# Tensor product of a graph layer: the sixteen operand planes are summed by TensorE alone, with no folding adds on VectorE

## The edit

The folding adds on VectorE, and the semaphore by which TensorE waited for them, are taken out. TensorE sums all 16 planes in both steps of a pack. A plane takes two matmul instructions in the trace, as the operands are FP32.

```diff
-FOLDS = (3, 2) * PACKS
...
                     pe.wait_ge(sum_free, q + 1)
                     pe.wait_ge(prod_done, q * (3 * GROUPS) + 3 * GROUPS + 6)
-                    order = [j for j in range(FOLDS[s], JC) if not JC // 2 <= j < JC // 2 + FOLDS[s]]
-                    for n, j in enumerate(order):
-                        nc.tensor.matmul(into, ident[:, :], prod[r][:, :, j, :], start=(n == 0), stop=False)
-                    pe.wait_ge(prod_ready, q + 1)
-                    for j in range(FOLDS[s]):
-                        last_mm = nc.tensor.matmul(into, ident[:, :], prod[r][:, :, j, :], start=False, stop=(j == FOLDS[s] - 1))
+                    for j in range(JC):
+                        last_mm = nc.tensor.matmul(into, ident[:, :], prod[r][:, :, j, :], start=(j == 0), stop=(j == JC - 1))
                     last_mm.then_inc(sum_ready, 1)
...
-                def fold(i, j, s):
-
-                    q = i * (TURN * SPP) + j * SPP + s
-                    r = (j * SPP + s) % 2
-                    vec.wait_ge(prod_done, q * (3 * GROUPS) + 3 * GROUPS + 6)
-                    v.tensor_tensor(prod[r][:, :, 0:FOLDS[s], :], prod[r][:, :, 0:FOLDS[s], :], prod[r][:, :, JC // 2:JC // 2 + FOLDS[s], :], ALU.add).then_inc(prod_ready, 1)
...
                         products(i, j, 0, first)
-                        fold(i, j, 0)
                         products(i, j, 1, first)
-                        fold(i, j, 1)
```

More of the change, by code:

```diff
@@ L922, in tensor_product @@
         feat_free, frame_free, stored = sem("feat_free"), sem("frame_free4"), sem("stored4")
-        radial_ready, prod_done, prod_ready, sum_ready, sum_free = (sem(n) for n in (
-            "radial_ready", "prod_done", "prod_ready", "sum_ready", "sum_free"))
+        radial_ready, prod_done, sum_ready, sum_free = (sem(n) for n in (
+            "radial_ready", "prod_done", "sum_ready", "sum_free"))
         ops_copied, turned_ready, turned_copied, ops_free, flags_ready, red_free, scanned, run_copied = (sem(n) for n in (
```

## What the kernel has to compute

```python
def _L1_gnn_ref(features, abs_distances, rel_vec, edge_index, w1, b1, w2, b2):
    src, dst = (edge_index[0], edge_index[1])
    R = jax.nn.relu(abs_distances[:, None] @ w1 + b1) @ w2 + b2
    Y = spherical_harmonics(rel_vec)
    Fj = features[src]
    ...
                acc = acc + _NORM[i] * jnp.einsum('euv,ef,evi,ofi->euo', Rb[..., k], Yf, Fb, C)
    ...
    out = jnp.zeros((features.shape[0], msg.shape[1]), dtype=features.dtype)
    out = out.at[dst].add(msg)
    return out
h = jnp.maximum(_layernorm(x, axis=-1), 0.0)
x = x + _L0_gnn_ref(h, ...)
h = jnp.maximum(_layernorm(x, axis=-1), 0.0)
x = x + _L1_gnn_ref(h, edge_weight, edge_attr_3, edge_index, ...)
```

## Where the time went without the edit

| | |
|---|---|
| median of 3 runs | 8651.43 us (8650.74 to 8652.55) |
| profiled execution, its own time | 8656.37 us |
| its span in the profile | 8653.3 us |
| busy over the span: PE, DVE, ACT, POOL | 42%, 63%, 22%, 75% |
| granted TensorE clock over the span | 0.723 |

### Profiler output for the unedited kernel

How to read it: one execution, slowest core, us unless ns; L and a number is a source line. 1 busy time by engine, 2 the same in 40 slices (tenths; PEclk the granted TensorE clock), 3 DMA queues, 4 the chain that set the end, 5 groups by cost and what they waited for, 6 DMA issues and landing times. The chain is left out here.

```text
span 8653.3 us, 65301 instructions
## 1 busy us (share of the span) xinstructions
PE 3594.9 (42%) x15884; PEld 2451.3 (28%) x15884; DVE 5469.9 (63%) x8641; ACT 1869.9 (22%) x2288; POOL 6496.6 (75%) x6677
## 2 busy tenths in 40 slices
PE   1000000000000000000058888888888888888882
PEld 0000000000000000000035556555555555555561
DVE  3244433444334443344369989899999998999993
ACT  0133322333223332233101111111111111111110
POOL 7777777777777777777667777777777777777775
PEclk6555555555555555555579999999999999999996
DMA  7334444344433444334222222222222222222221
GB/s 301 91 108 113 112 123 112 108 113 114 124 109 108 113 115 123 108 108 115 62 56 68 68 68 66 66 66 68 70 67 66 68 71 66 66 67 67 70 66 29
DMA packets 417112, 797.23 MB, mean 92 GB/s; under 512 B 166622, under 2 KB 244174, under 8 KB 404798
## 3 DMA queue, kind: packets, MB, share of 16 engines
q1 hardware_dynamic: 152488, 491.52, 19.3%
q0 software_dynamic: 213216, 166.16, 9.4%
q10 hardware_dynamic: 51126, 136.22, 4.2%
HBM read 499.75 MB, written 293.61 MB: 92 GB/s over the span
## 5 line engine op out<-in xcount | busy, mean ns | idle before, releaser
L984 POOL DMA_INDIRECT feat<-scratch_h,src x3132 | 3131.4, 1000 | 974.6 <-issue 954.1
L534 POOL DMA_INDIRECT kv<-scratch_kv,src_i x3132 | 2961.2, 945 | 959.5 <-issue 959.5
L1220 DVE TENSOR_TENSOR prod<-psR,ops 128x384 f32<-128x384 f32 (+1 forms) x3132 | 1914.9, 681 | 119.9 <-PE psR L1000 46.5
L1011 PE MATMUL psS<-prod,ident 128*128 128x288 f32 x7656 | 1976.1, 415 | 0.0
L798 PE MATMUL psA<-ident,tail 128*36 128x128 f32 x3 | 0.8, 414 | 3928.8 <-DVEq L823 3928.8
L1011 PEld LDWEIGHTS psS<-prod,ident 128*128 128x128 f32 x7656 | 1498.3, 197 | 418.2 <-issue 13.4
L999 PE MATMUL psR<-whigh,stack 128*128 128x384 f16 x3132 | 1072.0, 343 | 567.1 <-DVE prod L1220 557.2
L798 PEld LDWEIGHTS psA<-ident,tail 128*36 128x36 f32 x3 | 0.3, 129 | 3928.9 <-DVEq L823 3928.9
L688 DVE TENSOR_TENSOR qk<-psQ,kv 128x1728 f32<-128x1728 f32 x58 | 113.5, 1958 | 1554.2 <-DMA kv<-scratch_kv,src_i 1554.2
L1000 PE MATMUL psR<-wlow,capped 128*128 128x384 f16 x3132 | 1070.8, 343 | 0.0
L1047 ACT ACTIVATE ops<-feat 128x144 f32<-128x144 f32 x174 | 56.2, 323 | 2612.7 <-DMA feat<-scratch_h,src 2612.7
(11 more groups left out here) (253 smaller groups left out, 4187.8 us busy)
## 6 DMA issues: line engine op xcount, KB each, us to landing
w_row<-in_wT SPq DMA_DIRECT2D x232, 432.0 KB
stack<-scratch_hid SPq DMA_DIRECT2D x174, 576.0 KB
scratch_state<-out ACTq DMA_DIRECT2D x58, 1080.0 KB
kv<-scratch_kv,src_i POOLq DMA_INDIRECT x3132
qin<-scratch_qexp SPq DMA_DIRECT2D x58, 864.0 KB, 8.5
scratch_hid<-high SPq DMA_DIRECT2D x232, 216.0 KB, 3.1
scratch_hid<-low SPq DMA_DIRECT2D x232, 216.0 KB, 3.7
feat<-scratch_h,src POOLq DMA_INDIRECT x3132
```

Of the source, the lines that this page charges most:

```text
L534: nc.gpsimd.indirect_dma_start(kv[b][:, t, :], None, a["kv"], bass.IndirectOffsetOnAxis(ap=src_i[b][:, t:t + 1].bitcast(U32), axis=0)).the ...
L984: nc.gpsimd.indirect_dma_start(feat[h][:, t, :], None, a["h2"], bass.IndirectOffsetOnAxis(ap=src_i[b][:, h * PACK + t:h * PACK + t + 1].bi ...
L1011: nc.tensor.matmul(into, ident[:, :], prod[r][:, :, j, :], start=(n == 0), stop=False)
L1220: v.tensor_tensor(to[:, :, :, lo:lo + n], psR[:, g % 2, :, frm:frm + n * JC].rearrange("p t (j u) -> p t j u", j=JC), ops[j % 2][:, ts, x ...
```

## Measured

Run time stayed within half a per cent, down by 0.14%.

| | before | changed |
|---|---|---|
| median of 40 runs | 8651.2 us (8642.1 to 8663.4) | 8639.8 us (8636.5 to 8642.7) |
| ratio | | 0.9986, 95% interval 0.9981 to 0.9991 |
| profiled execution, its span | 8653.3 us | 8636.5 us |
| busy PE, DVE, POOL | 42%, 63%, 75% | 45%, 60%, 75% |
| sum of the tensor product's gathers (page) | 3131.4 us | 3110.6 us |

The change made the kernel faster by 11 us, where a loss of about 50 us had been forecast.

A forecast was written before the change was run, and what follows sets the result against it. GpSimd's gathers were taken to bound the kernel before, at 23.4 us a pack; the changed TensorE-VectorE loop would equal that, so half the clock dips, 0.3 us over 174 packs, add about 50 us: 8700 us, range 8652 to 8775.

The forecast's parts named there:

- GpSimd bounds the kernel before: Tensor product before the change: GpSimd's eighteen gathers, never waiting for a free buffer, make a pack of about 23.4 us.
- TensorE gains 2.43 us a pack, and its loop with VectorE then takes 23.4 us: Ten more sum instructions at 0.243 us on TensorE; its loop with VectorE goes from 22.0 to 23.4 us a pack.
- Half of the dips of TensorE's clock stay, 0.3 us a pack or 50 us: TensorE's clock dips cost 0.6 us a pack; shorter idle gaps remove half, leaving 0.3 us over 174 packs.
- The cost of a dip: In the tensor product, the mean clock of 0.97 was taken to cost some 0.6 us of TensorE's pack.
- the loop before: TensorE's loop with VectorE before the change: 22.0 us a pack, with over a microsecond to spare.
- Had all dips stayed: Case in which no dip of TensorE's clock goes away: a time of 8750 us or more.
- VectorE's folds are not on the path: VectorE's folding adds do not hold the pack, since VectorE idles about a microsecond per pack until the gathers land.
- The way to the other side: Rival: full clock, loop just under GpSimd's pace; 8651 us or a few less; chance of within 0.2% was 0.27.

## Review

### Why the prediction was wrong, and where it was right

The kernel became faster by 0.14% (ratio 0.9986, interval 0.9981 to 0.9991; 8651.2 to 8639.8 us) and 8700 us was forecast. The main cause of the measured time: the changed kernel runs in a loop between TensorE and VectorE, TensorE's clock is granted in full through the whole stage but its first 50 us, and so practically every pack of 18 gathers takes 23.37 us. The gathers on GpSimd, which held the kernel before, had kept it at 23.48 us. Over the 174 packs that is 174 x 0.11 = 19 us, near the 17 us by which the profiled span fell and above the 11 us between the medians.

- **GpSimd bounds the kernel before: right.** With 17 gathers in place of 18 in each pack, the kernel before took 0.9904 of its time. The pack was put at 23.4 us, though, from a stretch where a gather took 0.996 us; over the whole stage it is (3131.4 + 954.1)/174 = 23.48 us. So the loop at full clock came out 0.11 us a pack under GpSimd's pace, where the forecast had the two equal. This is the smaller part of the miss.
- **TensorE gains 2.43 us a pack, and its loop with VectorE then takes 23.4 us: right.** The loop runs from VectorE's products over both sums of TensorE back to the products. It measured 23.37 us. With 17 gathers in place of 18 the changed kernel still took 23.37 us a pack (8646.93 us, ratio 0.9971), where 220 us would have come back had GpSimd set the pace. With the folds kept beside the full sums, the loop was 24.46 us long, and the kernel slower by 2.99%.
- **Half of the dips of TensorE's clock stay, 0.3 us a pack or 50 us: wrong, and this is the step that failed.** The granted clock was 0.95 to 0.97 in this stage before and 1.00 after, so the term was 0 and not 50 us. More matmuls alone do not keep the dips away; as far as the runs show, the shorter idle time does: with the folds kept and all sixteen planes summed, TensorE had as many matmuls as in the changed kernel, but stood idle 1.74 us before one group of R in every pack, behind a fold, and 57 of 173 packs had a dip. In the changed kernel no gap after the stage's start is over 1.01 us. The prediction named that effect and gave it half.
- **The cost of a dip was also put too low.** All dips together were taken as 0.6 us a pack and the loop before as 22.0 us, with over a microsecond to spare. With the folds kept and all planes summed, packs with a dip lasted 26.15 us against 24.46, so one costs 1.69 us; and with 17 gathers a pack the kernel before took 22.04 us in packs without a dip and 23.01 us on average. The loop before had about half a microsecond to spare. Had all dips stayed, the loss would have been well over the 100 us forecast for that case (an estimate from these runs: about 0.97 us a pack, 169 us, less the 19 us above).
- **VectorE's folds are not on the path: right by waits, wrong by contention.** They made no gather wait, yet they stretched gathers beside them: the 10th and 11th gather of a pack took 985 and 967 ns before and 943 and 944 after, 0.065 us or 11 us in the stage. The folds also ran beside the 14th to 16th gather, where their share is not told apart from that of the instruction behind them. The Trainium skill says of this, in "GPSIMD Engine Reference", section "1. Specifications", that GpSimd's SBUF interfaces are shared with VectorE and meet contention from VectorE's instructions with two SBUF inputs. The traces agree: the folds, with two SBUF inputs, stretch gathers, and beside the products alone, with one input in PSUM, 1325 gathers of the kernel before took 944 ns on average and none over 961.
- **The way to the other side is what happened**: the clock stays full and the loop fits just under the old pace. The measured ratio lies within the 0.2% on either side that had a chance of 0.27.

Nor is the removal of the folds a gain by itself. Without folds and with TensorE's old 27 planes the kernel took 1.0012 of before, and with 30 planes (two planes left out, four matmul instructions less a pack) 1.0037, beside 0.9988 for the changed kernel on that same chip. Less work cost 43 us, and the gathers account for it (3114.3 us against 3156.7 in sum): without the loop's hold VectorE's two-input instructions fall at another place of the gathers, and the 15th gather takes 1382 ns against 1083.

That the gathers in the changed kernel never wait and still keep exactly the loop's pace looks like chance. The traces suggest that they are kept in step. Take the time from the start of a pack of gathers to the next turning back on VectorE (`back`, line 1223): where it was 17.75 to 18.25 us (129 of 173 packs), that pack of gathers took 23.45 us on average; at 17.25 to 17.75 us (25 packs) it took 22.96, and at 16.50 to 16.75 us (16 packs) 23.37. So mostly a pack of gathers that has fallen behind VectorE is a shorter one, though not in proportion. A second trace of the changed kernel reads alike (23.46 us in 113 packs, 23.10 in 33). That this keeps the two in step is argued and not shown, as no run here moved that place by itself. Nor is it shown whether the length of a single gap or TensorE's idle time in sum brings the clock's dips. In the kernels with dips nearly every dip follows a gap of 1.4 us or more, with 30 planes too (21 dips), but many such gaps have no dip behind them.

### What to carry to other kernels

Where two paths lie within half a per cent of each other, compute each from the whole stage and not from a window, and ask of every absorbed delay whether the change also takes away its cause: a dip of TensorE's clock that follows an idle gap can go when the gap goes. To tell which path holds a kernel, shorten one of them by a known amount (here one gather in eighteen) rather than read who waits. An engine without any wait, as GpSimd here, may be the limit, or may only run in step with another's pace.

### What the runs showed of the hardware that was not expected

- An indirect gather of 128 rows takes GpSimd 0.944 us by itself and up to 1.76 us beside VectorE's instructions with two SBUF inputs (the longest, in the kernel before, was beside a fold). How much it grows goes with where in the gather they begin: beside the same two additions it took 1.48 us on average with 30 planes and 1.12 us in the changed kernel, and beside the first addition and the small copy ahead of it 64 gathers of the kernel before did not grow at all (0.944 us). The six longest gathers in each of three traces (1.60 to 1.76 us; the kernel before, the changed one and the one with 30 planes) all began 0.06 to 0.18 us after such an instruction did. Beside products that read PSUM it does not grow.
- Less work made the kernel slower, by 43 us for four matmul instructions less in each of 174 packs, while GpSimd waited in neither; only the gathers' mean duration tells of it (994 against 1008 ns).
- In the changed kernel TensorE's clock stayed at its upper level of 2.4 GHz from some 50 us after the start of the stage to its end, with idle gaps of at most 1.01 us. With the folds kept beside as many matmuls, and gaps of 1.01 and 1.74 us in each pack, it fell to 1.2 GHz in 57 of 173 packs, and each fall cost 1.69 us. In the kernel before, with a gap of 1.74 us or more in nearly every pack, it fell 85 times.
